# Four states' lower scan outputs kept in PSUM, and attention scores moved ahead of V products, in a two-block vision tower

## The diff under test

In the scan GpSimd's eleven lower products become twelve (all states but 4, 9, 13 and 15). States 4, 9 and 13 scan their upper half first and their lower half second; the lower output goes in place into the PSUM banks that hold the input term. VectorE multiplies it by the row of C, from PSUM, after the first scan of the next state, and TensorE waits for that product before it writes these banks again. State 15 scans both halves into PSUM, the lower into the other pair of banks, and its products read PSUM. In the attention, the scores of quad 2 move ahead of the first V pair, and those of quad 3 ahead of the second and the third pair. The three outer edits, of GpSimd's and ScalarE's waits, follow the order of the halves.

```diff
@@ -369,7 +369,9 @@
 
         YG = [(0, 1), (2,), (3, 4)]
         YG_M = [(0, 1), (2,), (3,)]
-        BY_POOL = (0, 1, 2, 4, 5, 6, 8, 9, 10, 12, 13)
+        BY_POOL = tuple(n for n in range(NS) if n not in (4, 9, 13, 15))
+        IB = [PS[:, 2 * q:2 + 2 * q, :].rearrange("p b n -> p (b n)")[:, 0:NT] for q in range(2)]
+        HALF_OF = [(0, 1) if n in BY_POOL or n == NS - 1 else (1, 0) for n in range(NS)]
         YT_PARTS = ((0, 3 * P), (3 * P, NT - 3 * P))
 
         def token_rows(a, t):
@@ -664,7 +666,7 @@
                         pool.wait_ge(hc_used, n - 2)
                     nc.gpsimd.tensor_tensor(hc[:, n % 3, :], hs[:, n % STATES, 0, :], cb[:, n % CROWS, :],
                                             ALU.mult).then_inc(hcg_ready, 1)
-                pool.wait_ge(scanned, 2 * n + 2)
+                pool.wait_ge(scanned, 2 * n + 1 + HALF_OF[n].index(1))
                 if n >= 3:
                     pool.wait_ge(upper_used, n - 2)
                 nc.gpsimd.tensor_tensor(hc[:, 3 + n % 3, :], hs[:, n % STATES, 1, :], cb[:, n % CROWS, :],
@@ -873,8 +875,8 @@
             act.wait_ge(a_ring_ready, 1)
             act.wait_ge(a_ring_ready, 2)
             for n in range(NS):
-                for c in range(2):
-                    k = 2 * n + c
+                for at, c in enumerate(HALF_OF[n]):
+                    k = 2 * n + at
                     if k >= BA:
                         act.wait_ge(scanned, k - BA + 1)
                     if n == 0:
@@ -1371,28 +1373,39 @@
             dve.wait_ge(ib_mm, 2)
             for c in range(2):
                 scan_half(c, 1)
-            IB = [PS[:, 2 * q:2 + 2 * q, :].rearrange("p b n -> p (b n)")[:, 0:NT] for q in range(2)]
+
+            def own_product(n, scans):
+                rows_landed(dve, n)
+                dve.wait_ge(scanned, scans)
+                dve.wait_ge(hc_used, n - 2)
+                nc.vector.tensor_tensor(hc[:, n % 3, :], IB[n % 2 if n < NS - 1 else 0], cb[:, n % CROWS, :],
+                                        ALU.mult).then_inc(hc_ready, 1)
+
             for n in range(1, NS):
                 dve.wait_ge(ib_mm, n + 2)
-                for c in range(2):
-                    k = 2 * n + c
+                for at, c in enumerate(HALF_OF[n]):
+                    k = 2 * n + at
                     dve.wait_ge(barA_ready, k + 1)
-                    if n >= STATES and c:
-                        dve.wait_ge(hcp_ready, n - STATES + 1)
-                    elif n >= STATES:
-                        low_product(dve, n - STATES)
-                    nc.vector.tensor_tensor_scan(hs[:, n % STATES, c, :], barA[:, k % BA, :], IB[n % 2], 0.0, ALU.mult, ALU.add).then_inc(scanned, 1)
-                    if n not in BY_POOL and c == (n < NS - 1):
-                        rows_landed(dve, n)
-                        dve.wait_ge(scanned, 2 * n + 1)
-                        if n >= 3:
-                            dve.wait_ge(hc_used, n - 2)
-                        nc.vector.tensor_tensor(hc[:, n % 3, :], hs[:, n % STATES, 0, :], cb[:, n % CROWS, :],
-                                                ALU.mult).then_inc(hc_ready, 1)
+                    if n == NS - 1:
+                        to = IB[c]
+                        dve.wait_ge(scanned, k)
+                    elif n in BY_POOL or c:
+                        to = hs[:, n % STATES, c, :]
+                        if n >= STATES and c:
+                            dve.wait_ge(hcp_ready, n - STATES + 1)
+                        elif n >= STATES:
+                            low_product(dve, n - STATES)
+                    else:
+                        to = IB[n % 2]
+                    nc.vector.tensor_tensor_scan(to, barA[:, k % BA, :], IB[n % 2], 0.0, ALU.mult, ALU.add).then_inc(scanned, 1)
+                    if at == 0 and n - 1 > 0 and n - 1 not in BY_POOL:
+                        own_product(n - 1, 2 * n)
+                    if at == 0 and n == NS - 1:
+                        own_product(n, 2 * n + 1)
             dve.wait_ge(scanned, 2 * NS)
             dve.wait_ge(upper_used, NS - 3)
             for x in (slice(c0, c0 + width) for c0, width in YT_PARTS):
-                nc.vector.tensor_tensor(hc[:, 3 + (NS - 1) % 3, x], hs[:, (NS - 1) % STATES, 1, x], cb[:, (NS - 1) % CROWS, x],
+                nc.vector.tensor_tensor(hc[:, 3 + (NS - 1) % 3, x], IB[1][:, x], cb[:, (NS - 1) % CROWS, x],
                                         ALU.mult).then_inc(hc_ready, 1)
             c0, width = YT_PARTS[1]
             dve.wait_ge(yT_mm, PATCHED + 3)
@@ -1786,16 +1799,16 @@
                               start=True, stop=True)
                 last.then_inc(v_mm, 1)
 
+            pe.wait_ge(rope_done, 6)
+            scores_of(0, 2)
             pe.wait_ge(rope_read, 7)
             make_v(0)
-            pe.wait_ge(rope_done, 6)
-            scores_of(0, 2)
+            pe.wait_ge(rope_done, 7)
+            pe.wait_ge(rope_turned, 17)
+            scores_of(0, 3).then_inc(s_mm, 1)
             make_v(1)
             pe.wait_ge(rope_read, 8)
             make_v(2)
-            pe.wait_ge(rope_done, 7)
-            pe.wait_ge(rope_turned, 17)
-            scores_of(0, 3).then_inc(s_mm, 1)
 
             def transpose_p(u):
                 rows = GROUPS[u // 2][1]
@@ -2048,10 +2061,10 @@
                                                du[:, c, t * P:t * P + ROWS[t]], ident[:, :])
                 return last
 
-            def broadcast(bank, row, n, done, row_of=sel):
-
-                mm(PS[:, bank, 0:512], row_of[:, n, :], row[:, 0:512], start=True, stop=True)
-                mm(PS[:, bank + 1, 0:NT - 512], row_of[:, n, :], row[:, 512:NT], start=True, stop=True).then_inc(done, 1)
+            def broadcast(row, n, row_of=sel):
+
+                mm(IB[n % 2][:, 0:512], row_of[:, n, :], row[:, 0:512], start=True, stop=True)
+                mm(IB[n % 2][:, 512:NT], row_of[:, n, :], row[:, 512:NT], start=True, stop=True).then_inc(ib_mm, 1)
 
             def add_low(n):
                 low_product(pe, n)
@@ -2067,23 +2080,25 @@
                 mm(PS[:, n, 0:HALF], sel_f[:, 0, :], inpT[:, half(n)], start=True, stop=True).then_inc(ib_mm, 1)
             keep_busy(7, 3)
             pe.wait_ge(du_ready, 3)
-            broadcast(2, inpT, 1, ib_mm, sel_f)
+            broadcast(inpT, 1, sel_f)
             keep_busy(7, 2)
             pe.wait_ge(b_c_ready, 4)
             add_to_yT(du[:, 0, :], 0, start=True)
             pe.wait_ge(scanned, 2)
-            broadcast(0, inpT, 2, ib_mm, sel_f)
+            broadcast(inpT, 2, sel_f)
             add_to_yT(du[:, 1, :], 1, start=True)
             add_h(0)
             pe.wait_ge(scanned, 4)
             pe.wait_ge(inp_part, 3)
-            broadcast(2, inp3, 3, ib_mm)
+            broadcast(inp3, 3)
             add_h(1)
             for n in range(4, NS):
                 add_low(n - 4)
                 add_up(n - 4)
                 pe.wait_ge(scanned, 2 * n - 2)
-                broadcast(2 * (n % 2), inp3, n, ib_mm)
+                if n - 2 not in BY_POOL:
+                    low_product(pe, n - 2)
+                broadcast(inp3, n)
             for n in range(NS - 4, NS - 2):
                 add_low(n)
                 add_up(n)
```

## The computation

```python
# attention, 16 heads: content part (16 wide) and rope part (32 wide)
q = jnp.concatenate([q_content, q_rope], axis=-1)
k = jnp.concatenate([k_content, k_rope], axis=-1)
scores = jnp.einsum('bhqd,bhkd->bhqk', q, k) * scale
scores = jnp.where(causal[None, None], scores, jnp.float32(-jnp.inf))
attn = jax.nn.softmax(scores, axis=-1)
out = jnp.einsum('bhqk,bhkd->bhqd', attn, v)
...
# scan, 16 states n for each of 256 channels d
def step(h, inp):
    dtt, ut, bt, ct = inp
    dA = dtt[:, :, None] * A
    barA = jnp.exp(dA)
    inp_term = jnp.einsum('bdn,bn,bd->bn', dA, bt, ut)
    h = barA * h + inp_term[:, None, :]
    y = jnp.einsum('bdn,bn->bd', h, ct) + Dp * ut
    return (h, y)
```

## Where the time went without the edit

| | |
|---|---|
| time, median of 3 runs | 404.78 us (403.87 to 405.51) |
| profiled execution, its own time | 403.67 us |
| its span | 402.0 us |
| TensorE busy | 379.5 us (94%) |
| VectorE busy | 249.6 us (62%) |
| GpSimd busy | 148.8 us (37%) |
| ScalarE busy | 145.6 us (36%) |

### One profiled run, no edit

One profiled execution on the slowest core, in us unless ns is written; L12 is line 12 of the kernel. 1 busy time (PEld: TensorE's weight loads), 2 busy tenths in 40 slices (PEclk: granted clock), 3 DMA queues, 4 the chain that ended last, 5 costly groups with the idle time before them and its releaser, 6 DMA issues. The chain is left out here.

```text
span 402.0 us, 8240 instructions
## 1 busy us (share of the span) xinstructions
PE 379.5 (94%) x2711; PEld 297.2 (74%) x2711; DVE 249.6 (62%) x637; ACT 145.6 (36%) x367; POOL 148.8 (37%) x123
## 2 busy tenths in 40 slices
PE   8989979879999999999999999969999999999994
PEld 5767647667789999999886476546666787788863
DVE  1749777856961122221356999997879765666546
ACT  1051377884421111122207965551600133323310
POOL 3005435440047200100570189971000276755550
PEclk9999999999999999999999999999999999999998
DMA  7655492001059878784342143320104777977564
GB/s 242 219 151 183 108 377 95 2 3 62 2 159 391 312 272 292 265 278 144 97 129 91 50 156 118 110 78 2 61 4 121 241 209 200 260 201 188 99 155 132
DMA packets 32464, 62.88 MB, mean 156 GB/s; under 512 B 6606, under 2 KB 20285, under 8 KB 30125
## 3 DMA queue, kind: packets, MB, share of 16 engines
q1 hardware_dynamic: 26861, 51.14, 38.6%
q0 software_dynamic: 5280, 11.03, 11.8%
q10 hardware_dynamic: 288, 0.26, 0.2%
HBM read 49.80 MB, written 12.63 MB: 155 GB/s over the span
## 5 line engine op out<-in xcount | busy, mean ns | idle before, releaser
L2124 PE MATMUL PS<-xT,w1s 128*128 128x384 f32 (+2 forms) x192 | 53.0, 417 | 0.0
L2124 PEld LDWEIGHTS PS<-xT,w1s 128*128 128x128 f32 x192 | 33.1, 190 | 12.1 <-issue 0.4
L679 POOL DMA_INDIRECT scratch<-xg,idx_nxt x18 | 17.9, 995 | 60.2 <-DVE idx_nxt L1556 39.6
L1384 DVE TENSOR_TENSOR_SCAN scratch<-scratch,PS 128x592 f32<-128x592 f32 x30 | 38.9, 1360 | 0.0
L2034 PE MATMUL PS<-scratch,ident 128*128 128x384 f32 (+1 forms) x136 | 37.8, 422 | 0.7 <-POOL scratch L670 0.7
L1971 PE MATMUL PS<-scratch,w0dn 128*128 128x144 f32 (+1 forms) x256 | 37.0, 298 | 0.0
L1960 PE MATMUL PS<-scratch,w0up 128*128 128x144 f32 (+1 forms) x256 | 36.7, 296 | 0.0
L849 ACT ACTIVATE scratch<-PS 128x288 f32<-128x288 f32 (+1 forms) x32 | 13.8, 431 | 60.6 <-PE PS L1960 60.6
L1960 PEld LDWEIGHTS PS<-scratch,w0up 128*128 128x128 f32 x256 | 34.7, 190 | 0.2 <-DVE scratch L1266 0.2
L1971 PEld LDWEIGHTS PS<-scratch,w0dn 128*128 128x128 f32 x256 | 34.7, 190 | 0.2
L2034 PEld LDWEIGHTS PS<-scratch,ident 128*128 128x128 f32 x136 | 24.1, 190 | 11.9 <-POOL scratch L670 1.0
(11 more groups left out here) (346 smaller groups left out, 745.3 us busy)
## 6 DMA issues: line engine op xcount, KB each, us to landing
w0dn<-in_w0dn SPq DMA_DIRECT2D x9, 1024.0 KB, 6.3
w0up<-in_w0up SPq DMA_DIRECT2D x9, 1024.0 KB, 6.5
w0dn<-in_w SPq DMA_DIRECT2D x16, 384.0 KB, 3.8
scratch<-rows_c SPq DMA_DIRECT2D x14, 296.0 KB, 3.3
w1s<-in_w SPq DMA_DIRECT2D x14, 256.0 KB, 3.2
by_expert<-zeros SPq DMA_DIRECT2D x1, 1920.0 KB, 11.5
w1s<-in_w SPq DMA_DIRECT2D x14, 128.0 KB, 3.8
w0up<-in_patchesT SPq DMA_DIRECT2D x6, 296.0 KB, 4.5
```

The costliest lines, as they stand in the source:

```text
L679: nc.gpsimd.indirect_dma_start(xe1[:, half, q, :], None, xg, bass.IndirectOffsetOnAxis(ap=idx_nxt[:, q:q + 1], axis=0)).then_inc(xe1_in[q] ...
L1384: nc.vector.tensor_tensor_scan(hs[:, n % STATES, c, :], barA[:, k % BA, :], IB[n % 2], 0.0, ALU.mult, ALU.add).then_inc(scanned, 1)
L2124: last = mm(PS[:, (2 * n if bank is None else bank) + j, 0:width], w1s[:, s, w:w + F1], xT[:, c, c0:c0 + width], start=c == 0, stop=c == 1)
```

## On the chip

Faster: a run takes 0.76% less time than it did.

The kernel with the change takes 401.64 us (median of 8 runs, 400.44 to 402.61), the kernel before 404.17 us in the same comparison (402.28 to 405.51). The ratio given with the comparison is 0.9924, with a 95% interval of 0.9898 to 0.9950: 3.1 us faster (0.0076 of 404.17), somewhere between 2.0 and 4.1 us. The two medians lie 2.5 us apart, which is inside that interval.

What follows compares the result with a forecast made beforehand. The prediction took TensorE, not VectorE, to set the scan's end, and expected the attention's gain to last. From 404.8 us it took 1.3 us (attention) and 0.9 us (scan), giving 402.6 us, range 401.2 to 404.4.

Steps and rivals of the forecast that it cites:

- the scan's term: End of the scan: TensorE's broadcast of the last state moves up by about 0.9 us, so -0.9 us.
- The attention's term: Attention, group 0: last quad's scores ahead of two V pairs move the exponentials up, lasting to the end: -1.3 us.
- VectorE's products: Scan: with one operand in PSUM each product takes about 0.75 us, also beside a busy GpSimd.
- The saving of VectorE over the whole scan: Scan: five products become four, plus state 15's split upper product as before; VectorE should save 3 to 4 us.
- VectorE does not set the end: Scan's end: TensorE works 8.38 us without a gap after the last broadcast; VectorE's last product ends before it is needed.
- The way to end slower: Scan: writing PSUM in place takes about 1 us longer, five times on VectorE: about 407.5 us; slower given 0.08.

## Looking back

### Why the prediction was right in its direction and short in its size

The forecast was 402.6 us, 2.2 us faster: 1.3 us from the attention and 0.9 us from the scan. The kernel takes 401.64 us; it is 3.1 us faster by the ratio (2.0 to 4.1), 2.5 us by the two medians. The way was right, and the median lies in the stated range, 401.2 to 404.4 us; the ratio applied to the 404.17 us before gives 401.1 us, just below it. The step that failed is the size of the scan's term: 0.9 us was put down for it, and 1.42 us were measured in the traces. The attention's term was short too, 1.3 us against 1.49 us.

- **The attention, forecast -1.3 us: right, slightly short.** The step was that the last quad's scores no longer stand behind two V pairs (2.10 us together), and that ScalarE's first exponential then comes earlier by its idle time less the delay of the first V pair. The exponentials came 1.49 us nearer to VectorE's last rope sum, which makes the last operand of these scores (2.61 us after its start instead of 4.10). With this part alone the kernel took a ratio of 0.9957 (0.9931 to 0.9983), 1.7 us less. ScalarE's first V copy was delayed by 0.38 us (from 0.27 to 0.65 us after the start of that sum) and not by the forecast's 0.6 us: the quad's scores now follow those of the two before without a break, 48 matmuls in 1.44 us where 32 took 1.05 us.
- **VectorE's products, forecast 0.75 us each: right.** They take 754 ns with an operand in PSUM, three of four of them beside a busy GpSimd, and took 1436 ns on average with both in SBUF, up to 3.00 us. With these operands put back into SBUF, two of three took 2.02 and 3.21 us, and the kernel was 4.5 us slower than with them in PSUM. That is the main cause on the scan's side: the operand's place, not the number or order of the products. Of the 4.5 us, 3.7 are these three products' own time; 0.76 us come from a broadcast of TensorE that in this kernel, too, waits for the held product. The saving of VectorE over the whole scan was 3.0 us (43.35 instead of 46.36 us), at the low end of the forecast 3 to 4 us. The Trainium skill, "SBUF — State Buffer", section "SBUF: two separate sides", says that VectorE and GpSimd share a port pair that a VectorE operation with two SBUF inputs takes as an exclusive lock. The traces agree: the 3.21 us product ended 0.64 us after GpSimd's multiply, about its own working time, and the three products with one input in PSUM that ran beside GpSimd took 0.75 us each, not held at all.
- **VectorE does not set the end: right.** 1.46 us of products added behind the last scan left the scan at 46.09 us, to the hundredth, and the kernel no slower (ratio 0.9895, 0.9863 to 0.9927).
- **The scan, forecast -0.9 us: the term that was mis-sized.** It measured -1.42 us in the traces, from the first full-width scan to the end of TensorE's additions (47.51 to 46.09 us), and a ratio of 0.9968 (0.9945 to 0.9991), 1.3 us, with this part alone. The prediction gave no sum for its 0.9 us, only the direction of the new waits. Worked out afterwards from the two traces, a sum gives more: up to the last broadcast VectorE was held from its scans by 5.42 us of products (1.03, 1.48 and 2.91 us from the start of a product to the next scan). Now, before that broadcast, it does one more scan (1.28 us), waits 0.74 us for a broadcast and makes three products of 0.66 us: 4.0 us. That is 1.4 us less. Of it the last broadcast, which now waits for a product to end, came 1.24 us nearer to the first scan (37.63 instead of 38.87 us), and the row of additions behind it was 0.17 us shorter (8.21 instead of 8.38 us), for a reason that the traces don't show.
- **The way to end slower, a scan in PSUM that takes 1 us longer: did not come.** It takes 1377 ns against 1364 ns.
- **What the prediction did not see: TensorE's clock.** Before, VectorE's held product of state 11 left TensorE idle for 3.00 us. In one profile with this scan the clock then stayed at 2.4 GHz. In another it fell to 1.2 GHz, eight matmuls took 4.30 instead of 2.23 us, and the scan grew from 47.51 to 50.05 us. With the change the longest such wait in the scan is 1.69 us, and no profile with it shows a fall there. The clocks of all executions agree: the mean granted clock is below 0.990 in 6 of 31 executions of the kernel before and in 3 of 12 with the attention part alone, but in none of 26 with the new scan (8 with the whole change, 12 with the scan part alone, 6 with two products added). With the operands put back into SBUF it is below 0.990 in 7 of 10. The six of the kernel before took 406.7 us on average, its other 25 took 404.7; so an estimated 0.4 us of its mean comes from them. Where in those executions the clock fell is not shown, as they left no trace.

The main cause of the outcome is thus two gains that add up: 1.7 us from the attention's order (ratio 0.9957 with that part alone) and 1.3 us from the scan, whose products VectorE reads from PSUM (0.9968 with that part alone). Their product, 0.9925, agrees with the change's 0.9924; each ratio is known to about 0.0025 to each side, so this shows the sum to within some 1.4 us.

### What to carry to other kernels

Where VectorE and GpSimd both multiply SBUF by SBUF, leave one operand of VectorE's product in PSUM if the value can be made there: here it brought a product from 1436 to 754 ns, and writing the scan there cost 13 ns. On an engine that runs without a gap, ask which of its outputs somebody waits for last, and put that one in front (the scores ahead of V: 1.49 us). Of what an engine saves, only the part up to the last thing that it hands over counts: VectorE finished 3.0 us earlier after its first scan (43.35 instead of 46.36 us), and the scan ended 1.42 us earlier.

### What was not expected of the hardware

- TensorE's granted clock is part of the price of a wait. After 3.00 us idle it fell to half in one profile and not in another; after 4.16 us idle it fell, and eight matmuls took 3.92 instead of 2.23 us. After 1.69 us it did not fall. The Trainium skill, "TensorE: Matmul & The Clock Gate", section "What's actually happening", says that a clock gate lets TensorE run at full rate only while it has been busy; the falls behind idle time agree (0.50 in 266 to 272 us with the attention part alone).
- A fall also came without idle time ahead of it: in three of four profiles with the attention change, and in neither of two without it, the clock fell between 97 and 99 us, after more than seven microseconds in which the profile shows TensorE busy all the time. It cost some 1.3 us: from the last rope sum to the first full-width scan it was 182.8 us in the changed kernel, with the fall, and 181.5 us in the kernel with the operands of VectorE's products put back into SBUF, which has the same attention and no fall there. The same section of the Trainium skill, "TensorE: Matmul & The Clock Gate", ties the rate to how busy TensorE has been recently; these falls show that busy time as the profile counts it was not enough to keep it. Why TensorE falls there was not tried and stays open. That the attention change causes it is not shown: six profiles are few, and over all executions the mean clock is no lower with that change (0.9917 on average with it alone, 0.9924 before; 0.9951 with the whole change, 0.9946 with the scan part alone).
